# Fused cross-attention block: mixing lags its scores by two units, PSUM banks moved from the query-major to the key-major scores, K and Q of a coming batch in units 1 to 3

## The edit

Three banks for `ps_t`, two for `ps_s`, four buffers for the exponentials `pr`. `mix` of unit u-2 instead of u-1 runs in unit u, the last two at the end of the step. K of a coming batch moves from units 3 and 4 to 1 and 2, xT from 3 to 2, Q from 4 to 3, and ScalarE's splits from 5 and 8 to 4 and 7. `HEADS_BY` stays.

```diff
+NT_BANKS, NS_BANKS, NPR = 3, 2, 4
+LAG = 2
...
-        pr = sb("pr", [P, 3, G * LQ])
+        pr = sb("pr", [P, NPR, G * LQ])
...
-        ps_t = pb("ps_t", [P, 2, 512])
-        ps_s = pb("ps_s", [P, 3, 512])
+        ps_t = pb("ps_t", [P, NT_BANKS, 512])
+        ps_s = pb("ps_s", [P, NS_BANKS, 512])
...
-        K0_AT, XT_AT, K1_AT, Q_AT = 3, 3, 4, 4
-        P0_AT, STEPS_AT, P1_AT = 5, 5, 8
-        Q1T_AT, H0_AT, H1_AT, Q2T_AT, V0_AT, V1_AT = 6, 7, 8, 10, 11, 11
+        K0_AT, XT_AT, K1_AT, Q_AT = 1, 2, 2, 3
+        P0_AT, STEPS_AT, P1_AT = 4, 5, 7
+        Q1T_AT, H0_AT, H1_AT, Q2T_AT, V0_AT = 6, 7, 8, 10, 11
...
-                    wait(pe, s_read, NH * b + max(s - 2, 0))
-                    MM(ps_s[:, s % 3, 0:LK], stk_q[0:TR, b % RING, s, :], stk_k[0:TR, b % RING, s, :],
+                    wait(pe, s_read, NH * b + max(s - NS_BANKS + 1, 0))
+                    MM(ps_s[:, s % NS_BANKS, 0:LK], stk_q[0:TR, b % RING, s, :], stk_k[0:TR, b % RING, s, :],
...
-                    if st.attn and u > 0:
-                        mix(b, u - 1, st)
+                    if st.attn and u >= LAG:
+                        mix(b, u - LAG, st)
...
-                if st.maxs and V1_AT < UNITS:
+                if st.attn:
+                    mix(b, UNITS - 2, st)
+                if st.maxs:
                     values(b + 1, st, 1)
                 if st.attn:
                     mix(b, UNITS - 1, st)
```

More of the change, by code:

```diff
@@ L447, in _ @@
         def _(act):
-            act.sem_inc(exp_done, 2)
+            act.sem_inc(exp_done, NT_BANKS)
             act.sem_inc(raw_done, 1)
@@ L489, in exps @@
                 act.wait_ge(pv_done, UNITS * b + u + 1)
-                nc.scalar.activation(pr[0:KEYS[c], u % 3, :], ps_t[0:KEYS[c], u % 2, 0:G * LQ], ACT.Exp,
+                nc.scalar.activation(pr[0:KEYS[c], u % NPR, :], ps_t[0:KEYS[c], u % NT_BANKS, 0:G * LQ], ACT.Exp,
                                      scale=SCALE).then_inc(exp_done, 1)
@@ L544, in step @@
                 if st.attn:
-                    act.wait_ge(pv_done, 3 + UNITS * (b + 1))
+                    act.wait_ge(pv_done, NPR + UNITS * (b + 1))
                     nc.scalar.activation(raw[:, :, :], ps_o[:, 0:NH // G * LQ].rearrange("p (g q) -> p g q", q=LQ),
@@ L613, in maxes @@
                     dv.wait_ge(s_full, NH * b + s + 1)
-                    V.reduce_max(mx[:, s:s + 1], ps_s[0:LQ, s % 3, 0:LK], AX_X).then_inc(s_read, 1)
+                    V.reduce_max(mx[:, s:s + 1], ps_s[0:LQ, s % NS_BANKS, 0:LK], AX_X).then_inc(s_read, 1)
             def minus_max(b):
@@ L636, in values @@
                 if b >= 2:
-                    dv.wait_ge(pv_done, 3 + UNITS * (b - 1))
+                    dv.wait_ge(pv_done, NPR + UNITS * (b - 1))
                 for c in chunks:
@@ L800, in _ @@
             MM = nc.tensor.matmul
-            pe.sem_inc(pv_done, 3)
+            pe.sem_inc(pv_done, NPR)
             def xT(b, st):
@@ L864, in scores_k @@
                     s = g * G + j
-                    last = MM(ps_t[:, u % 2, j * LQ:(j + 1) * LQ],
+                    last = MM(ps_t[:, u % NT_BANKS, j * LQ:(j + 1) * LQ],
                               stk_k[:, b % RING, s, KOFF[c]:KOFF[c] + P], stk_q[:, b % RING, s, 0:LQ],
@@ L881, in mix @@
                         pe.wait_ge(w_scaled, 1)
-                pe.wait_ge(exp_done, 2 + UNITS * b + u + 1)
+                pe.wait_ge(exp_done, NT_BANKS + UNITS * b + u + 1)
                 for j in range(G):
                     last = MM(ps_o[32 * j:32 * j + 32, g * LQ:(g + 1) * LQ], va[0:KEYS[c], b % 2, c, g * G + j, :],
-                              pr[0:KEYS[c], u % 3, j * LQ:(j + 1) * LQ], start=(c == 0), stop=(c == NC - 1))
+                              pr[0:KEYS[c], u % NPR, j * LQ:(j + 1) * LQ], start=(c == 0), stop=(c == NC - 1))
                 last.then_inc(pv_done, 1)
@@ L972, in step @@
                     mix(b, UNITS - 1, st)
-                if st.maxs and V1_AT == UNITS:
-                    values(b + 1, st, 1)
                 if st.maxs and not st.attn:
```

## The computation

```python
x = x + tanh(g_xattn) * mha(layernorm(x), ctx)     # q, k, v, dense: 256 x 256, with biases
# mha: scores = q @ k.T / 4 ; attn = softmax(scores) ; (attn @ v) @ dense.T + bias
x = x + tanh(g_ffn) * ffn(layernorm(x))            # 256 -> 1024, gelu, 1024 -> 256
# bitlinear: einsum(act_quant(rmsnorm(x)), weight_quant(w)) + b
```

## The kernel as it stood

| | before |
|---|---|
| median of 3 runs | 250.23 us (249.13 to 252.05) |
| the profiled execution, its own time | 249.76 us |
| its span | 247.9 us |
| TensorE matmul busy (PE) | 184.4 us, 74% |
| TensorE weight load busy (PEld) | 111.5 us, 45% |
| VectorE busy (DVE) | 157.0 us, 63% |
| ScalarE busy (ACT) | 135.3 us, 55% |
| GpSimd busy (POOL) | 76.6 us, 31% |

### Its profile

One profiled execution on the slowest core, in us unless ns is written; L12 is line 12 of the kernel. 1 busy time (PEld: TensorE's weight loads), 2 busy tenths in 40 slices (PEclk: granted clock), 3 DMA queues, 4 the chain that ended last, 5 costly groups with the idle time before them and its releaser, 6 DMA issues.

```text
span 247.9 us, 4756 instructions
## 1 busy us (share of the span) xinstructions
PE 184.4 (74%) x1778; PEld 111.5 (45%) x1786; DVE 157.0 (63%) x457; ACT 135.3 (55%) x227; POOL 76.6 (31%) x66
## 2 busy tenths in 40 slices
PE   0095695899889959887988889798878988552403
PEld 0043531654556536455646556564553554330202
DVE  0080359447878786779687877877698866364340
ACT  0033453238146495958686785959585488732411
POOL 8803357526514301621170144016213002113010
PEclk9999555579999999999999999999997999975555
DMA  5932699404420630352053216103500000000000
GB/s 155 273 141 57 186 335 249 120 0 113 134 60 20 193 95 0 84 164 80 0 139 108 80 35 171 49 12 109 136 17 3 0 1 22 3 17 0 0 17 17
DMA packets 17969, 21.04 MB, mean 85 GB/s; under 512 B 2266, under 2 KB 16154, under 8 KB 17690
## 3 DMA queue, kind: packets, MB, share of 16 engines
q1 hardware_dynamic: 17946, 20.74, 29.9%
HBM read 7.84 MB, written 0.82 MB: 35 GB/s over the span
## 4 chain that ended last, share of the span: by engine, by line
PE 48%; ACT 15%; issue 15%; DVE 14%; DMA 5%; POOL 1%; POOLq 0%; SPq 0%; ACTq 0%; DVEq 0%
PE ps_o L884 10%; PE ps_m L835 7%; PE ps_m L815 7%; PE ps_t L865 6%; PE ps_s L847 5%; DVE mx L614 5%; DMA x_sb<-x 4%; PE ps_m L825 3%; PE ps_m L926 3%; ACT L506 3%; ACT pr L490 3%; ACT hg L506 2%; ACT parts L478 2%; PE ps_m L934 1%; PE ps_m L941 1%
## 5 line engine op out<-in xcount | busy, mean ns | idle before, releaser
L614 DVE TENSOR_REDUCE mx<-ps_s 100x1 f32<-100x361 f32 x128 | 60.6, 526 | 20.5 <-PE ps_s L847 20.4
L490 ACT ACTIVATE pr<-ps_t 128x400 f32<-128x400 f32 (+1 forms) x96 | 46.6, 501 | 28.8 <-PE ps_t L865 28.2
L884 PE MATMUL ps_o<-pr,va 128*32 128x100 f32 (+1 forms) x768 | 37.1, 266 | 10.6 <-ACT pr L490 10.6
L847 PE MATMUL ps_s<-stk_k,stk_q 96*128 96x361 bf16 x128 | 35.2, 350 | 1.3 <-DVE mx L614 1.1
L815 PE MATMUL ps_m<-ctx_sb,w_sb 128*128 128x361 f32 x64 | 26.4, 546 | 12.7 <-DMA w_sb<-wT 12.7
L865 PE MATMUL ps_t<-stk_q,stk_k 98*128 98x100 bf16 x384 | 32.8, 213 | 0.5 <-DMA stk_q<-nmT 0.5
L884 PEld LDWEIGHTS ps_o<-pr,va 128*32 128x32 f32 (+1 forms) x768 | 15.6, 109 | 30.1 <-issue 20.6
L407 POOL TENSOR_TENSOR xb<-x,b2g 100x256 f32<-100x256 f32 x8 | 5.9, 737 | 74.5 <-DVE mvf L666 74.5
L865 PEld LDWEIGHTS ps_t<-stk_q,stk_k 98*128 98x128 bf16 x384 | 22.0, 100 | 13.8 <-issue 5.9
L835 PE MATMUL ps_m<-w_sb,ctx_sb 128*128 128x256 f32 (+1 forms) x96 | 27.1, 423 | 1.0 <-ACT kqf L462 0.7
L386 POOL TENSOR_TENSOR res<-kqf,parts 128x978 f32<-128x978 f32 x8 | 16.5, 2058 | 28.1 <-ACT parts L478 28.1
(11 more groups left out here) (94 smaller groups left out, 278.5 us busy)
## 6 DMA issues: line engine op xcount, KB each, us to landing
stk_k<-parts SPq DMA_DIRECT2D x48, 180.5 KB, 2.9
stk_q<-parts SPq DMA_DIRECT2D x48, 64.0 KB, 2.4
ctx_sb<-ctxT SPq DMA_DIRECT2D x8, 361.0 KB, 3.1
w_sb<-w1T SPq DMA_DIRECT2D x1, 1024.0 KB, 5.2
w_sb<-w2T SPq DMA_DIRECT2D x1, 1024.0 KB, 7.8
row_sb<-rows SPq DMA_DIRECT2D x1, 897.0 KB, 12.3
x_sb<-x SPq DMA_DIRECT2D x1, 800.0 KB
out<-yo SPq DMA_DIRECT2D x8, 100.0 KB
```

Source lines behind the costliest of these rows:

```text
L490: nc.scalar.activation(pr[0:KEYS[c], u % 3, :], ps_t[0:KEYS[c], u % 2, 0:G * LQ], ACT.Exp, scale=SCALE).then_inc(exp_done, 1)
L614: V.reduce_max(mx[:, s:s + 1], ps_s[0:LQ, s % 3, 0:LK], AX_X).then_inc(s_read, 1)
L847: MM(ps_s[:, s % 3, 0:LK], stk_q[0:TR, b % RING, s, :], stk_k[0:TR, b % RING, s, :], start=True, stop=True).then_inc(s_full, 1)
L884: last = MM(ps_o[32 * j:32 * j + 32, g * LQ:(g + 1) * LQ], va[0:KEYS[c], b % 2, c, g * G + j, :], pr[0:KEYS[c], u % 3, j * LQ:(j + 1) * LQ ...
```

## A guess before measuring

TensorE sets the pace, its matmuls busy 20.22 of 22.80 us a step. Costs of 1.2 + 0.8 + 0.2 less 1.58 give +0.6 us in six steps, about +3.6 us; the ends cancel: 253.8 us, range 246.5 to 259.

## Measured

Change in run time: +11.0%.

The changed kernel takes 278.44 us (275.55 to 281.12, four runs) against 251.14 us of the kernel before in the same comparison: 1.1103 times as long, 95% interval 1.1029 to 1.1176.

What follows compares the result with a forecast made beforehand.

Steps and rivals of the forecast that it cites:

- The gain: TensorE's waits for an exponential, 1.10 us ahead of the first mix and 0.48 us in unit 7, go: 1.58 us a step.
- The cost at head 5: With two banks head 5 waits until head 3 is read, behind VectorE's later chain of factors: 1.2 us a step.
- The cost of two banks in the bursts of three heads in units 10 and 11: In two late bursts the third head waits about 0.4 us for the first one's bank: 0.8 us a step.
- The ends of the run: Scores ahead of the first attention add about 0.5 us; the last attention step, where only the lag acts, gives that back.
- strongest way to the other side: Heads' waits lie in time VectorE or ScalarE cost anyway; two thirds of 1.58 us stay: 243 us; faster by over 1%: 0.30.

## Afterwards

### Why the prediction was wrong

It said slower, and it named the waits for a maximum that came, but 253.8 us with a range of 246.5 to 259; the kernel takes 278.4 us. It mis-sized what the lag would win and what two banks would cost, and had no term for TensorE's clock.

**The main cause of the outcome is the third query-major bank that was given away.** Such a bank of PSUM holds the scores of one head until VectorE has taken their maximum. With two banks TensorE may be only two heads ahead of VectorE's maxima; the order of the program sends them in bursts of two and three and lets VectorE be busy with a chain of small operations while heads 3 to 6 are due. Giving that bank back, with everything else of the change kept, the kernel took 253.3 us; moving it to the key-major scores in the kernel before, and changing nothing else, cost 16 us (266.4 us). The rest of the way to 278.4 us is the meeting of two banks with K0 and K1, the two halves of a coming batch's K, ahead of head 0: with K, xT, Q and ScalarE's splits in their old units, and the two banks and the lag kept, it took 264.6 us. With three query-major banks, lag and new places together cost 1.1%.

The scarce thing is the bank, not an engine. The Trainium skill ("PSUM — Partial Sum Buffer", in the section "PSUM: the matmul accumulator") gives eight banks of 2 KiB in a partition; the kernel's allocation uses all eight, so a bank for one side is a bank less for the other (no run here tries a ninth). The two runs above give the price of that bank with and without the rest of the change.

Positions below are those of the same matmul in one step at full clock, counted from the step's first key-major scores, the changed kernel against the kernel before.

- **The gain: the waits for an exponential go, 1.58 us a step.** They went, but were not won. At the start of the step the 1.10 us gave way to a 0.47 us wait of K1 for ScalarE to evict K0, which stands in the same bank; with short pauses ahead of Q and of the next mix as well, TensorE came to head 3 0.62 us ahead; the mix still owed taken off, 0.31 us was gained. The 0.48 us of wait in unit 7 turned into a 0.48 us wait for a maximum, while the prediction had set 0.2 us against it. This term of the sum was mis-sized: 0.3 us net stayed.
- **The cost at head 5: K1 ahead of head 0 makes VectorE's chain of factors late, and head 5 waits, 1.2 us.** Right in kind: the chain ended 1.5 us later in the step, where about 1 had been expected, and head 5 waited 1.05 us. Head 6 waited a little too, so TensorE lost 1.51 us of position between head 3 and unit 7 (from 0.62 ahead to 0.89 behind).
- **The cost of two banks in the bursts of three heads in units 10 and 11: the third head waits about 0.4 us, 0.8 us a step.** The waits were 0.47 us each; measured by position units 10 and 11 lost 0.65 and 0.52 us, 1.17 together.
- **Left out: the end of the step.** Splitting the two halves of the values by a mix, and doing the mix that was owed, cost the last 0.49 us. The sum is -0.31 - 0.31 (owed) + 1.51 + 0.01 (unit 7) + 0.65 + 0.52 + 0.49 = 2.56 us a step at full clock, where the prediction had 0.6.
- **Left out: the step without K and Q of a coming batch.** The last of the six steps that have query-major scores beside a running attention was taken to be like the others. It has no K ahead of its heads, so TensorE comes to them still sooner: it waited 0.77 us for an exponential and 1.11 us for a maximum as early as unit 3, its granted clock was 0.70 instead of 0.92, and it took 28.1 instead of 21.3 us. It still took 26.6 us with useless matmuls put into the later waits. How much of its loss is waits and how much is clock stays open.
- **Left out: TensorE's clock, the largest miss.** The prediction had no term for it; its step of reference ran at a granted clock of 1.00. The new idle gaps cost that: over six steps that have query-major scores beside an attention (all but the first such step) it was 0.86, where the kernel before had 0.99, and useless matmuls put into the waits, with the waits as long as ever, brought the first five of them back to 1.00 and the six back from 165.90 to 152.85 us. The first five of these steps, which have K and Q of a coming batch, took 112.8 us before, 137.8 us in the changed kernel and 126.3 us with those matmuls, so 13.5 us of their loss are waits and order and 11.5 are clock. Of the 31.8 us lost in all six, 13 came back with the clock; the other 18.8 are waits and order, and in the sixth step still some clock.
- **The ends of the run.** The last attention step was to give back about 0.5 us. It gave 1.5 us, of which 1.0 came from a granted clock of 1.00 instead of 0.50 in its last matmuls. The 0.5 us set for the scores ahead of the first attention is not seen: that stretch took 68.26 instead of 68.92 us, at different granted clocks (0.85 and 0.80).

The Trainium skill ("TensorE: Matmul & The Clock Gate", Part 1) says that the gate sets TensorE's clock by how busy the engine has been recently. The runs agree: in the changed kernel the clock was 1.00 up to 161 us and 0.51 from 161 to 175 us, behind waits of 1.05 and 0.48 us, and with matmuls put into the waits it was 0.97 over the six steps instead of 0.86. The same waits one step earlier brought no fall, though.

The prediction's strongest way to the other side, that the heads' waits lie in time which other engines would have cost anyway, fails: no other engine was busy for more than 17.98 of the 25.33 us of a step (VectorE), and the step grew with the waits. The 243 us given for this way lay outside the prediction's own range.

### What to carry to other kernels

When a ring of buffers gives up one, look at the largest burst that the program's fixed order sends into it, and at what its reader is doing at that moment: the price is paid per burst, and a share of busy time (VectorE 63% before) does not show it. Work moved forward to fill one engine's gap moves everything behind it in that engine's order back; follow the engines that wait for those results. Where TensorE runs at full clock and is nearly always busy, count a new wait twice, once as itself and once as a risk for the clock; here, in five steps, the clock cost 11.5 us and the waits with the new order 13.5 us.

### What the runs showed of the hardware

TensorE's clock fell in a step where no wait was longer than 1.05 us: between 149.78 and 180.16 us in the changed kernel the clock went to 0.51 for some 14 us and that step took 30.4 us, while the step just before it, in the same order and with waits for a maximum of 1.05, 0.48, 0.47 and 0.47 us, ran at 1.00 and took 25.3 us. So the same pattern of work cost 5 us once and nothing the other time, in one execution. In five of the six steps that have query-major scores beside an attention (the first such step left out) a fall came shortly behind the step's longest wait for a maximum, 1.03 to 1.11 us. The kernel before had waits of up to 1.5 us, mostly without a fall, but fewer: 25 in the six steps, 15.9 us in sum, at a granted clock of 0.99, against 39 and 22.9 us at 0.86. Idle gaps filled with useless matmuls were worth 10 us of 278; which gaps bring a fall and which do not was not measured.
